# Reading a routed block's table entry once instead of twice, and in another place

## The chip, the cores and the metric

The kernel runs on one core of a Trainium2 chip. Its metric is the device time of one launch in microseconds (us); smaller is better. Engines are named as the profile names them: PE is TensorE (matmuls), PEld its weight loads, DVE is VectorE, ACT is ScalarE, POOL is GpSimd, SP is SyncE. A q behind a name (PEldq) marks an instruction that the engine's sequencer carries out by itself, such as reading a word of a table into a register.

## The reference

A stack of four layers works on `x`, 8 sequences of 112 tokens with 512 features. Each layer is a cross attention followed by a feed-forward part. In layers 0, 1 and 2 the feed-forward part is a mixture of 16 experts: a router picks 2, 4 and 6 experts for each of the 896 tokens. Cut to what matters (layer 1; layer 0 has `gelu` and biases, 2 experts and width 256, layer 2 has 6 experts):

```python
scores = jax.nn.softmax(x @ gate_w.T, axis=-1)
topk_w, topk_i = jax.lax.top_k(scores, K)
...
gact = jax.nn.silu(jnp.einsum('ech,ehi->eci', xg, w_gate))
mid = gact * jnp.einsum('ech,ehi->eci', xg, w_up)
eout = jnp.einsum('eci,eih->ech', mid, w_down) * wbuf[..., None]
```

Each expert thus multiplies only the tokens that were routed to it.

## The kernel before

Stages follow one another, with a barrier between them. A router stage sorts the tokens into blocks of 128 rows, each of one expert. It also writes `s.table`, a row of integers in SBUF: for block n, which of the two weight buffers holds its expert (0 or 1), and which counts the two semaphores of the loads must have reached before these weights may be used. These three numbers are the block's entry.

`routed_blocks_stage` then works through the blocks. The number of blocks is known only on the chip, so each engine runs a loop over pairs of blocks: `over_blocks` issues `first()` for block 0, then in each turn `step` for an odd block (`v` is 1) and for the even one behind it (`v` is 0), and `last()` for the last, odd block. In the profiled execution layer 0 has 22 blocks (10 turns of the loop), layer 1 has 32 (15 turns) and layer 2 has 50 (24 turns).

PE's share of a step n is, in this order: `turn_h(n - 1)` transposes the previous block's hidden rows (L1165), `gate_up(n)` multiplies block n's rows by the gate and the up weights (L1156), `turn_x(n + 1)` transposes the next block's rows (L1139), and `down(n - 1)` multiplies the previous block's hidden rows by the down weights (L1175).
The other engines have no part in the change. ACT copies the turned rows and applies the activation, DVE multiplies and copies, ACT also issues the stores, POOL gathers the rows of a later block, and SP loads the weights of expert e+2 into the buffer of expert e. SP's order is fixed: gate and up weights (L817, L818) and in layer 0 the bias rows (L776) once the old expert's last up product is done, then the down weights (L825, L827) once its last down product is done, then the next expert.

Of the kernel before, what the change touches and what calls it, by code (L numbers as in the profile page):

```python
# [746 lines left out]
def load_inc(layer):  # L747

    return 16 * (3 if layer == 0 else 2)
# [305 lines left out]
def routed_blocks_stage(nc, s, name, layer, top_k, ring, shared, width, func):  # L1055
# [10 lines left out]
    with ExitStack() as ctx:  # L1066
# [21 lines left out]
        def over_blocks(eng, first, step, last):  # L1088

            pairs = pairs_less_one(eng, s, top_k)  # L1090
            first()
            with eng.Fori(0, pairs) as i:
                step(i * 2 + 1, 1, i)
                step(i * 2 + 2, 0, i + 1)
            last(pairs * 2 + 1, 1, pairs)

        @block.sync
        def _(sp):
            with sp.Fori(1, E // 2) as i:
                for v in range(2):  # L1100

                    free_at = sp.value_load(s.table[0:1, bass.ds(i * 2 + (3 * MAX_BLOCKS + v), 1)], min_val=0,
                                            max_val=MAX_BLOCKS)
                    sp.wait_ge(u_done, free_at + 2)
                    ring.load_gate_up(sp, i * 2 + v, v)
                    if bias_rows is not None:
                        sp.wait_ge(h_done, free_at + 2)
                        ring.load_biases(sp, i * 2 + v, v)
                    sp.wait_ge(y_done, free_at + 2)  # L1110
                    ring.load_down(sp, i * 2 + v, v)
# [16 lines left out]
        @block.tensor  # L1128
        def _(pe):
            pe.sem_inc(tx_done, 2)  # L1130
            pe.sem_inc(u_done, 2)
            pe.sem_inc(th_done, 2)
            pe.sem_inc(y_done, 2)

            def turn_x(n, v, m):
                pe.wait_ge(xg_loaded[v], m * 16 + 16)
                pe.wait_ge(xT_copied, n + 1)
                for k in range(KD):
                    mm = pe.transpose(bank_x[:, k * BLK:(k + 1) * BLK], xg[:, v, k * 128:(k + 1) * 128], s.ident[:, :])  # L1139
                mm.then_inc(tx_done, 1)  # L1140

            def look_up(n):

                return (pe.value_load(s.table[0:1, bass.ds(n, 1)], min_val=0, max_val=1),  # L1144
                        [pe.value_load(s.table[0:1, bass.ds(n + (w + 1) * MAX_BLOCKS, 1)], min_val=1,  # L1145
                                       max_val=1 + load_inc(layer) * E // 2) for w in range(2)])

            def gate_up(n, v, m, entry):
                at, need = entry
                for w in range(2):  # L1150
                    pe.wait_ge(w_loaded[w], need[w])
                pe.wait_ge(xT_copied, n + 2)
                pe.wait_ge(h_done, n + 1)
                for w, bank, done in ((wg, bank_g[v], g_done), (wu, bank_u[v], u_done)):
                    for k in range(KD):
                        mm = pe.matmul(bank[:, 0:width], xT[:, v, k, :],  # L1156
                                       w[:, bass.ds(at, 1), k, :].rearrange("p o f -> p (o f)"),
                                       start=(k == 0), stop=(k == KD - 1))
                    mm.then_inc(done, 1)

            def turn_h(n, v, m):
                pe.wait_ge(h_done, n + 3)
                pe.wait_ge(hT_copied, n + 1)
                for c, (f0, fn) in enumerate(chunks):
                    mm = pe.transpose(bank_h[0:fn, c * BLK:(c + 1) * BLK], h[:, v, f0:f0 + fn], s.ident[:, :])  # L1165
                mm.then_inc(th_done, 1)

            def down(n, v, m, entry):
                at, need = entry
                for w in range(2):  # L1170
                    pe.wait_ge(d_loaded[w], need[w])
                pe.wait_ge(hT_copied, n + 2)
                pe.wait_ge(y_copied, n + 1)
                for c, (f0, fn) in enumerate(chunks):
                    mm = pe.matmul(bank_y[v][:, :], hT[0:fn, v, c, :],  # L1175
                                   wd[0:fn, bass.ds(at, 1), c, :].rearrange("p o f -> p (o f)"),
                                   start=(c == 0), stop=(c == FC - 1))
                mm.then_inc(y_done, 1)

            def first():  # L1180
                turn_x(0, 0, 0)
                gate_up(0, 0, 0, look_up(0))
                turn_x(1, 1, 0)

            def step(n, v, m):

                now, before = look_up(n), look_up(n - 1)
                turn_h(n - 1, 1 - v, m)
                gate_up(n, v, m, now)
                turn_x(n + 1, 1 - v, m + v)  # L1190
                down(n - 1, 1 - v, m, before)

            def last(n, v, m):
                now, before = look_up(n), look_up(n - 1)
                turn_h(n - 1, 1 - v, m)
                gate_up(n, v, m, now)
                down(n - 1, 1 - v, m, before)
                turn_h(n, v, m)
                down(n, v, m, now)

            over_blocks(pe, first, step, last)

        @block.scalar
# [1634 lines left out]
```

## Time and profile before

| what | value |
|---|---|
| median of 3 runs | 2488.05 us (2482.48 to 2490.73) |
| the profiled execution's own time | 2491.34 us |
| its span | 2489.5 us |
| mean granted TensorE clock | 0.965 |
| PE busy | 2293.0 us, 92% of the span |
| PEld busy | 1374.3 us, 55% |
| DVE busy | 985.5 us, 40% |
| ACT busy | 712.7 us, 29% |
| POOL busy | 371.7 us, 15% |

The span runs from the first to the last instruction of the program, and the execution's time is 1.8 us more.
### The profile page before, as it was taken

The page shows a single profiled execution, that of the slowest core. Times are in us where ns is not written, and L with a number is a line of the kernel's source. Part 1 is how long each engine was busy: PE and PEld are TensorE (multiplying, and loading weights), DVE is VectorE, ACT ScalarE, POOL GpSimd, SP SyncE. Part 2 cuts the span into 40 slices and gives each one's busy share as a digit, 9 for nine tenths or more (in the row PEclk, how much of TensorE's full clock was granted, in tenths as well). Part 3 has the DMA queues.
Part 4 walks back from the last instruction along what each step waited for, and adds up shares of the span by engine and source line. Part 5 has one row for each costly group of instructions (what it writes and reads, how often), then busy time and mean ns, then how long its engine had stood idle before and what let it go on. Part 6 is the DMA issues. An engine that isn't in the chain of part 4 may idle for free. (4 is left out here: it accounts for less than half of the span.)

```text
span 2489.5 us, 33488 instructions
## 1 busy us (share of the span) xinstructions
PE 2293.0 (92%) x9625; PEld 1374.3 (55%) x9626; DVE 985.5 (40%) x2515; ACT 712.7 (29%) x1666; POOL 371.7 (15%) x513
## 2 busy tenths in 40 slices
PE   7899999988888899998999998699999999789898
PEld 4444444444555566666455654255566555346587
DVE  5645455443334333345522223771222222602275
ACT  2445353630110566665011110211111110151221
POOL 6100000001122100000011114401111112500062
PEclk9999999998999999999999998799999999899999
DMA  9401010032774100002355654043444452551220
GB/s 344 121 1 35 0 35 0 0 115 71 247 235 132 30 18 10 10 14 69 115 178 190 203 164 161 26 161 107 135 145 159 146 166 81 177 190 41 88 89 30
DMA packets 169969, 263.71 MB, mean 106 GB/s; under 512 B 13135, under 2 KB 106703, under 8 KB 169374
## 3 DMA queue, kind: packets, MB, share of 16 engines
q1 hardware_dynamic: 139869, 186.06, 23.0%
q0 software_dynamic: 15040, 49.30, 6.7%
q10 hardware_dynamic: 14976, 27.27, 2.9%
q8 instruction: 49, 0.80, 0.1%
q14 instruction: 35, 0.28, 0.0%
HBM read 212.78 MB, written 49.81 MB: 105 GB/s over the span
## 5 line engine op out<-in xcount | busy, mean ns | idle before, releaser
L1175 PE MATMUL bank<-f2r_wd,f2b_hT 128*128 (+1 forms) x300 | 137.2, 593 | 1.4 <-DVE f2b_hT L1279 1.4
L1156 PE MATMUL bank<-f2r_wg,f2b_xT 128*128 x400 | 129.2, 467 | 2.0 <-issue 2.0
L1156 PE MATMUL bank<-f2r_wu,f2b_xT 128*128 x400 | 126.7, 459 | 0.0
L1266 DVE TENSOR_TENSOR f2b_h<-bank,f2b_acted 128x352 f32<-128x352 f32 x50 | 26.2, 524 | 202.7 <-PE bank L1156 202.7
L1613 PE MATMUL bank<-l0a_vo,l0a_zT 128*128 128x512 f32 x224 | 101.5, 596 | 3.2 <-DVE l0a_zT L1776 3.2
L1156 PEld LDWEIGHTS bank<-f2r_wu,f2b_xT 128*128 128x128 f32 x400 | 76.3, 191 | 42.6 <-issue 0.5
L1677 ACT ACTIVATE l0a_p<-l0a_p,l0a_low 112x375 f32<-112x375 f32 x128 | 77.2, 607 | 77.5 <-DVE l0a_low L1767 76.4
L1757 DVE CUSTOM_DVE_ANT_0 l0a_p<-bank,xn 112x375 f32<-112x375 f32 x128 | 70.3, 549 | 67.5 <-PE bank L1585 35.7
L1583 PE MATMUL bank<-l_kvcT,xnT 128*112 128x375 f32 x256 | 92.3, 482 | 5.0 <-ACT xnT L1706 5.0
L1951 PEld LDWEIGHTS bank<-l1w_v,ctxT 128*125 128x125 f32 x768 | 88.7, 188 | 8.4 <-issue 0.6
L2515 POOL TENSOR_SCALAR f_below<-l_raw,l_half 128x512 f32<-128x512 f32 x33 | 58.3, 1781 | 233.6 <-POOLq L300 200.0
L1156 PEld LDWEIGHTS bank<-f2r_wg,f2b_xT 128*128 128x128 f32 x400 | 73.1, 193 | 35.1 <-issue 4.0
L1175 PE MATMUL bank<-f1r_wd,f1b_hT 128*128 (+1 forms) x192 | 87.9, 593 | 1.4 <-DVE f1b_hT L1279 1.4
L1219 ACT ACTIVATE f2b_acted<-bank 128x352 f32<-128x352 f32 x50 | 23.2, 464 | 230.2 <-PE bank L1156 230.2
L1951 PE MATMUL bank<-l1w_v,ctxT 128*125 128x128 f32 x768 | 89.0, 273 | 0.0
L1940 PE MATMUL bank<-ctxT,l1w_k 128*128 128x375 f32 x256 | 86.5, 480 | 1.0 <-ACT l1a_pT L2068 1.0
L1156 PE MATMUL bank<-f1r_wg,f1b_xT 128*128 x256 | 83.4, 470 | 1.6 <-ACT f1b_xT L1212 1.3
L341 PE MATMUL bank<-ident,xn 128*128 128x128 f32 x168 | 33.7, 387 | 54.6 <-DVE xn L318 54.6
L1271 DVE COPY f2b_y<-bank 128x512 f32<-128x512 f32 x50 | 34.6, 691 | 123.3 <-PE bank L1175 123.3
L1156 PE MATMUL bank<-f1r_wu,f1b_xT 128*128 x256 | 81.0, 459 | 0.0
L1175 PEld LDWEIGHTS bank<-f2r_wd,f2b_hT 128*128 128x128 f32 (+1 forms) x300 | 53.3, 191 | 49.6 <-issue 49.4
L2530 PE MATMUL bank<-f_xr,f_tern 128*128 128x448 f32 x352 | 74.2, 371 | 7.0 <-DVE f_tern L2585 5.4
(408 smaller groups left out, 4347.8 us busy)
## 6 DMA issues: line engine op xcount, KB each, us to landing
slot_rows<-zeros SPq DMA_DIRECT2D x2, 7424.0 KB, 38.0
slot_rows<-f2b_y ACTq DMA_DIRECT2D x50, 256.0 KB, 3.5
f1r_wg<-in_l_wg SPq DMA_DIRECT2D x16, 704.0 KB, 4.3
f1r_wu<-in_l_wu SPq DMA_DIRECT2D x16, 704.0 KB, 5.8
f2r_wg<-in_l_wg SPq DMA_DIRECT2D x16, 704.0 KB, 4.3
f2r_wu<-in_l_wu SPq DMA_DIRECT2D x16, 704.0 KB, 5.7
xn<-in_l_w_ffn SPq DMA_DIRECT2D x11, 768.0 KB, 4.4
l_raw<-in_l_w_ffn SPq DMA_DIRECT2D x11, 768.0 KB, 4.5
```

The lines of the kernel that those rows point to most:

```text
L341: mm = pe.transpose(s.bank[b % 4][:, k * P:(k + 1) * P], s.xn[:, b, k * 128:(k + 1) * 128], s.ident[0:P, 0:P])
L1156: mm = pe.matmul(bank[:, 0:width], xT[:, v, k, :], w[:, bass.ds(at, 1), k, :].rearrange("p o f -> p (o f)"), start=(k == 0), stop=(k == KD ...
L1175: mm = pe.matmul(bank_y[v][:, :], hT[0:fn, v, c, :], wd[0:fn, bass.ds(at, 1), c, :].rearrange("p o f -> p (o f)"), start=(c == 0), stop=(c ...
L1271: dve.tensor_copy(y[:, v, :], bank_y[v][:, :]).then_inc(y_copied, 1)
L1583: pe.matmul(s.bank[j][0:TOK, 0:T], qT[:, j, toks], a.kvcT[:, keys], start=True, stop=False)
L1613: mm = pe.matmul(s.bank[7][:, :], zT[:, i % 2, j, :], vo[:, j, :], start=(j == 0), stop=(j == GH - 1))
L1677: act.activation(p[:, b % 2, j, :], p[:, b % 2, j, :], ACT.Exp, bias=low[:, b % 2, j:j + 1], scale=SCALE0, accum_out=total[:, b % 2, j:j + ...
L1757: dve.tensor_tensor_reduce(out=p[:, b % 2, j, :], in0=s.bank[j][0:TOK, 0:T], in1=a.mask[:, b, :], scale=1.0, scalar=-3.0e38, op0=ALU.add, ...
L1940: mm = pe.matmul(bank_k[:, 0:T], w.k[:, k, :], s.ctxT[:, k, b * T:(b + 1) * T], start=(k == 0), stop=(k == KD - 1))
L1951: mm = pe.matmul(bank_v[0:TT, t * VB:(t + 1) * VB], s.ctxT[:, k, b * T + t * TT:b * T + (t + 1) * TT], w.v[:, k, :], start=(k == 0), stop= ...
L2515: pool.tensor_scalar(below[:, i % 2, :], t.raw[:, c % RAWS, m, :], t.half[:, 3 + m:4 + m], None, ALU.is_lt).then_inc(below_done, 1)
L2530: mm = pe.matmul(s.bank[2 * (n % 2) + m][:, 0:HALF], tern[:, c % TERNS, m, k * 128:(k + 1) * 128], xr[:, part, k, halves(half)], start=(pa ...
```

## The change

In the loop, only the block's own entry is looked up at the head of a step. An odd block's entry is kept in a list of the building program, that is in the same registers, and serves the even step behind it for `down`. In an odd step the entry of the block before is looked up after `gate_up` and `turn_x` have been issued, ahead of `down`. In the last block it is looked up after `gate_up`.

```diff
+            of_odd = []
+
             def step(n, v, m):
 
-                now, before = look_up(n), look_up(n - 1)
+                now = look_up(n)
                 turn_h(n - 1, 1 - v, m)
                 gate_up(n, v, m, now)
                 turn_x(n + 1, 1 - v, m + v)
+                if v:
+                    of_odd.append(now)
+                    before = look_up(n - 1)
+                else:
+                    before = of_odd.pop()
                 down(n - 1, 1 - v, m, before)
 
             def last(n, v, m):
-                now, before = look_up(n), look_up(n - 1)
+                now = look_up(n)
                 turn_h(n - 1, 1 - v, m)
                 gate_up(n, v, m, now)
-                down(n - 1, 1 - v, m, before)
+                down(n - 1, 1 - v, m, look_up(n - 1))
```

On PE, in layer 0, at the head of the odd step (`f0b_h` are the hidden rows), rows with a minus stand before the change alone:

```order
 L1145 TENSOR_LOAD table
 L1145 ISA x2
-L1144 ISA
-L1144 TENSOR_LOAD table
-L1144 ISA x2
-L1145 ISA
-L1145 TENSOR_LOAD table
-L1145 ISA x3
-L1145 TENSOR_LOAD table
-L1145 ISA x2
 L1162 REGISTER_ALU
 L1165 MATMUL bank<-ident,f0b_h 128x128 x2
```

The second group of three loads is gone from ahead of the odd step's `turn_h`.

On PE, in the same step, between `turn_x` (L1139) and `down` (L1175; `f0r_wd` are the down weights), rows with a plus stand there after the change alone:

```order
 L1139 MATMUL bank<-ident,f0r_xg 128x128 x4
+L1144 ISA
+L1144 TENSOR_LOAD table
+L1144 ISA x2
+L1145 ISA
+L1145 TENSOR_LOAD table
+L1145 ISA x3
+L1145 TENSOR_LOAD table
+L1145 ISA x2
 L1175 ISA
 L1175 MATMUL bank<-f0r_wd,f0b_hT 128x512
```

The group that left the head of the odd step stands here now.

On PE, in layer 0, at the head of the even step:

```order
 L1145 TENSOR_LOAD table
 L1145 ISA x2
-L1144 TENSOR_LOAD table
-L1144 ISA x2
-L1145 TENSOR_LOAD table
-L1145 ISA x2
-L1145 TENSOR_LOAD table
-L1145 ISA x2
 L1162 REGISTER_ALU
 L1165 MATMUL bank<-ident,f0b_h 128x128 x2
```

Here the second group is gone and comes back nowhere. Layers 1 and 2 change in the same places. On the other four engines nothing moves.

## Rows read from the trace of the kernel before

**Rows 1.** Busy time by stage: routed blocks of layer 0, then of layer 2 (PE first, PEclk third last).
```profile
602.00:772.00 170.00, 142.73 (x568) 100.68 (x568) 50.30 (x108) 22.29 (x44) 28.60 (x61) 0.94 0.66 213
1686.00:2098.00 412.00, 407.11 (x1449) 244.02 (x1450) 86.42 (x199) 53.04 (x100) 65.38 (x145) 0.99 0.42 135
```

**Rows 2.** Waits, 602 to 772 us: who waited, for whom, total us, times, longest.
```profile
PE bank L1165 <- issue: 13.2, 11, 1.7
```

**Rows 3.** PE's loads on L1144: duration ns min/median/max, first and last start.
```profile
L1144 PEldq TENSOR_LOAD <-table x205: 296/300/1073, 604.0 to 2083.6; - x103
```

**Rows 4.** PE in order of time, layer 0, 697 to 723 us: start, length, [idle before].
```profile
702.29 1.99 PE L1156 MATMUL bank<-f0r_wg,f0b_xT 128*128 x8
...
706.28 1.88 PE L1175 MATMUL bank<-f0r_wd,f0b_hT 128*128 x4
...
708.57 1.99 PE L1156 MATMUL bank<-f0r_wg,f0b_xT 128*128 x8
...
715.54 0.41 PE L1165 MATMUL bank<-ident,f0b_h 128*128 128x128 f32 x2 [1.10 <-issue]
715.87 1.99 PE L1156 MATMUL bank<-f0r_wg,f0b_xT 128*128 x8
```

**Rows 5.** PE in order of time, layer 0, 645 to 681 us.
```profile
653.83 0.41 PE L1165 MATMUL bank<-ident,f0b_h 128*128 128x128 f32 x2 [1.29 <-issue]
655.95 1.99 PE L1156 MATMUL bank<-f0r_wg,f0b_xT 128*128 x8 [1.71 <-issue]
...
669.41 0.41 PE L1165 MATMUL bank<-ident,f0b_h 128*128 128x128 f32 x2 [1.25 <-issue]
672.33 3.77 PE L1156 MATMUL bank<-f0r_wg,f0b_xT 128*128 x8 [2.52 <-issue]
...
678.98 1.88 PE L1175 MATMUL bank<-f0r_wd,f0b_hT 128*128 x4
...
680.91 0.38 PE L1156 MATMUL bank<-f0r_wg,f0b_xT 128*128 x1
```

**Rows 6.** Layer 0, PE's sequencer by line: branch, L1162, first loads, L1172.
```profile
L1092 PEldq COMPARE_BRANCH  x1: 208/208/208, 682.6 to 682.6; - x1
...
L1162 PEldq ALU_OP  x2: 32/34/36, 688.1 to 694.4; - x2
...
L1144 PEldq TENSOR_LOAD <-table x2: 297/302/308, 690.3 to 692.5; - x2
...
L1172 PEldq EVENT_SEMAPHORE  x1: 51/51/51, 689.7 to 689.7; - x1
```

**Rows 7.** PE in order of time, layer 0, 681 to 697 us.
```profile
684.81 1.88 PE L1175 MATMUL bank<-f0r_wd,f0b_hT 128*128 x4
...
692.61 1.88 PE L1175 MATMUL bank<-f0r_wd,f0b_hT 128*128 x4
```

**Rows 8.** Layer 2: the sequencer ahead of `down`, and PE's start of it.
```profile
L1172 PEldq EVENT_SEMAPHORE  x1: 51/51/51, 1829.2 to 1829.2; - x1
...
1833.26 2.74 PE L1175 MATMUL bank<-f2r_wd,f2b_hT 128*128 x6
```

**Rows 9.** PE in order of time, layer 0, 721 to 760 us.
```profile
729.36 0.41 PE L1165 MATMUL bank<-ident,f0b_h 128*128 128x128 f32 x2 [1.28 <-issue]
732.54 3.56 PE L1156 MATMUL bank<-f0r_wg,f0b_xT 128*128 x8 [2.78 <-DMA f0r_bias_rows<-in_l_bias_rows]
...
747.58 0.41 PE L1165 MATMUL bank<-ident,f0b_h 128*128 128x128 f32 x2 [1.70 <-issue]
750.08 3.77 PE L1156 MATMUL bank<-f0r_wg,f0b_xT 128*128 x8 [2.10 <-DMA f0r_bias_rows<-in_l_bias_rows]
```

**Rows 10.** SP's DMA issues, 720 to 733 us.
```profile
721.77 0.35 SPq L825 DMA_DIRECT2D f0r_wd<-in_l_wd  x1
...
723.87 0.39 SPq L817 DMA_DIRECT2D f0r_wg<-in_l_wg  x1
```

**Rows 11.** PE in order of time, layer 0, 617 to 642 us.
```profile
619.01 0.41 PE L1165 MATMUL bank<-ident,f0b_h 128*128 128x128 f32 x2 [0.17 <-issue]
```

## The prediction

> **What bounds the kernel now.** I read the busy time by stage first, since the change touches three stages only: the routed blocks of layers 0, 1 and 2. In layer 2 PE is busy 407.11 of 412 us, in layer 0 only 142.73 of 170 us [rows 1]. So PE bounds layer 2, and layer 1 is read the same way; anything taken from PE's sequencer there is worth nothing. In layer 0 something holds PE back. The waits name it: before `turn_h` (L1165) PE stands 13.2 us in 11 places, ended by "issue", which means that no other engine released it [rows 2]. The work was ready and the sequencer had not sent it.
>
> PE's order of time shows the rhythm. From one `gate_up` to the next is 6.28 us in one step (702.29 to 708.57) and 7.30 us in the following one (708.57 to 715.87), which holds a stop of 1.10 us [rows 4]. A step without a stop would be 3.99 us from `gate_up` to `down` (702.29 to 706.28) [rows 4] and 1.93 us from `down` to the next `gate_up` (678.98 to 680.91) [rows 5]: 5.92 us. So odd steps lose about 1.4 us and even ones 0.36.
>
> The sequencer's own rows say why. Each step has two groups of three look-ups at its head, and then L1162, the first instruction of `turn_h`. From one L1162 to the next the sequencer takes 694.4 - 688.1 = 6.3 us, the same as the array's 6.28, and the loads of two groups fill most of that: the first group begins at 690.3 and the second at 692.5, so the first takes 2.2 us, and the second 694.4 - 692.5 = 1.9 us [rows 6]. The array follows the sequencer here: a pair of blocks takes 6.28 + 7.30 = 13.6 us, where the array's own work is 2 x 5.92 = 11.84.
>
> **The change, part by part.**
>
> *The even step's second group goes.* That is 1.9 us of the sequencer per pair: 13.6 - 1.9 = 11.7 us, about the array's 11.84. In layer 0 the two are then level.
>
> *The odd step's second group leaves the place ahead of `turn_h`.* The best row for this is the step at 682.6 us, where the array had just had no stop. The branch is issued at 682.6 and L1162 at 688.1 [rows 6], 5.5 us, while PE finishes the `down` before it at 684.81 + 1.88 = 686.69 [rows 7]. Without 2.2 us L1162 comes at 685.9, and the transposes 0.2 us later, at 686.1: 0.6 us early. The stop in front of odd steps goes.
>
> *The same group now stands ahead of `down`.* The sequencer is at L1172, the first wait of `down`, at 689.7 [rows 6], and PE begins `down` at 692.61 [rows 7]: 2.9 us of cover. The group takes 2.2 and the rest of the issue about 0.3, so 0.4 us is left; the cover is `gate_up` and `turn_x` in the array. In layer 2 the cover is 4.05 us (1829.2 to 1833.26) [rows 8], so 1.5 us is left. In both I take zero, the value of the rows of this place. The bounds are 0 and, in layer 0, one load per group as slow as the longest on L1144, 1.07 us where the median is 0.30 [rows 3]: 0.77 against a margin of 0.4 is 0.4 late, 2.4 us over six pairs. A gain here is excluded, since these loads have no place of their own in the array.
>
> *The even step's `turn_h` keeps its small loss.* Between the odd `turn_h` and the even one stand two groups, as before, only parted by `down`. I leave its 0.36 us. At the other end it goes altogether, since the sequencer now comes early into the odd step.
>
> *The last block:* three loads go from its head to behind `gate_up`. In layer 0 this is one more odd step; in layers 1 and 2 it is covered as above.
>
> *Which stops can be cashed.* Ten of the eleven places are odd steps. Behind four of these stops PE stands again at once, in front of `gate_up`: 1.29 then 1.71, 1.25 then 2.52 [rows 5], 1.28 then 2.78, 1.70 then 2.10 us [rows 9]. There it waits for an expert's weights, and the releaser of the last two is the bias rows' DMA, the last piece of such a load. When this load starts is set by an earlier `down`: SP issues the down weights at 721.77 as the array ends a `down`, and only then the next gate weights, at 723.87 [rows 10]; the block that needs them starts at 732.54 [rows 9]. Taking a stop of PE out of this stretch moves neither end of it. The wait grows by what the stop gives. So these four, 1.29 + 1.25 + 1.28 + 1.70 = 5.52 us, are not cashed.
>
> The eleventh place of 13.2 us is an even step's 0.17 [rows 11]. What is left for the six free odd stops is 13.2 - 5.5 - 0.2 = 7.5 us. A printed stop is short of the real loss, since it is counted from a modelled end: 1.10 printed is 7.30 - 5.92 = 1.38 lost, 0.28 more. Six times 0.28 is 1.7.
>
> **The sum.** 7.5 + 1.7 = 9.2 us gained in layer 0, nothing in layers 1 and 2, nothing elsewhere. Bounds: 7.5 if the 0.28 stays behind (5.1 with the 2.4 above), and 9.2 + 4 x 0.36 = 10.6 if the loss of the even steps goes too, of which four lie outside the stretches of weights. The profiled execution is 2491.34 us, its span 2489.5. It would become 2482.1. That execution lies 3.3 us above the median of the runs, 2488.05, and the gain is taken from the median: 2488.05 - 9.2, or 2479 us.
>
> A rule on the sequencer's lead bears on the 0.36. In the step at 682.6 the sequencer had nothing to wait for, yet it was only 686.69 - 682.6 = 4.1 us ahead of the end of its own last product, less than one step of 5.92 [rows 6, 7]. The Trainium skill (Advanced Engine Details and Errata, "Engine Queue Depths") gives the engine a queue of 64, which, read as matmuls, is an estimated lead of two steps; by it the levelled sequencer would never run dry and the gain would be 10.6. The row's 4.1 us says the lead is shorter, so 9.2 stands.
>
> **The rivals.**
>
> *One more fall of the clock (0.17).* The waits for weights grow in one piece where two pieces stood. Behind three of the four, `gate_up` ran at the lower of the two clock levels, 1.2 GHz instead of 2.4, for a while: its first half took 3.77, 3.56 and 3.77 us against 1.99 [rows 5, 9], and layer 0's mean granted clock is 0.94 where layer 2 has 0.99 [rows 1]. Behind the stop of 1.29 + 1.71 it kept 1.99 [rows 5]. If the fourth falls as well, by the row of 672.33: 6.65 us from `gate_up` to `down` (to 678.98) [rows 5] against 3.99 [rows 4], so 2.7 us go: a gain of 6.5, 2481.6 us. For it speaks that the total idle there, 3.0 us, is not far from the 3.8 to 4.1 of the others; against it, that this total doesn't grow. The Trainium skill (TensorE: Matmul & The Clock Gate, "HAM oscillation — how this bites in real kernels") says that short bursts of matmuls between DMA waits keep falling back to the low clock; the three rows agree, and by the rule the fourth would join them.
>
> *The early odd step is late in half the cases (0.17).* The 0.6 us ahead of `turn_h` shrinks when the first load behind the branch is slow; the longest L1144 is 1.07 us [rows 3] and a step where it is slow keeps part of its stop. With half of each free stop left: 4.6 us gained, 2483.5 us.
>
> *Nothing limits at the weights (0.07).* If SP's loads start earlier by as much as PE does, the four other stops are cashed too: 5.5 + 4 x 0.28 = 6.6 more, 2472.3 us. Against it stands that the stretch begins with a `down` and holds nothing that moves.
>
> *Even steps gain as well (0.05):* 10.6 us gained, 2477.4 us, as above; the sequencer's 11.7 against the array's 11.84 speaks for it, the short lead against it.
>
> *Slower (0.04): the moved group misses its cover.* It stands in mid-step in all 49 odd steps of the three loops, and layers 1 and 2 have nothing to gain that would pay for it. It decides from the point where a group takes over 3.7 us in layers 1 and 2 (4.05 less 0.3), as with three loads of 1.07 instead of 0.30: 2.2 + 2.3 = 4.5 us, 0.75 late in 39 steps, 29 us, and 1.9 late in ten steps of layer 0, 19 us; less 9.2, some 39 us slower, 2527 us. Against it: the median of L1144 is 0.30 us, and the long ones are those behind a branch as far as the rows of the two groups show, since both at 690.3 and 692.5 took 0.3 [rows 6].
>
> **How the numbers follow.** The forecast has 0.50. A difference of 0.3%, 7.5 us, is about what a measurement of this kernel can tell from no change. The forecast's 9.2 is just over it, and medians of three runs out of a spread of 8 us can fall on either side: of its 0.50 I count 0.36 as faster. Of the clock's 0.17 some 0.05, of the late step's 0.17 some 0.02, and all of the 0.07 and the 0.05: 0.55 faster. Slower is 0.04, and 0.41 is left for no difference. The range: the bounds 7.5 and 10.6 make 2477 to 2481, the clock and the late step reach to 2484, and the scatter of a median adds 3 to 4 us on either side: 2473 to 2488. That leaves the slower case, half of the one at 2472 and the tails of the scatter outside.
>
> **What would show it.** In the changed kernel's waits for layer 0, "issue" before L1165 falls from 13.2 us to under 2, and the steps that had 1.1 to 1.3 us in front of `turn_h` have none. The waits in front of `gate_up` for weights grow from 1.71, 2.52, 2.78 and 2.10 to about 3.0 to 4.1. The loads on L1144 and L1145 are 49 x 3 = 147 fewer. No new wait stands before `down` (L1175) in any layer, and the stretches of layers 1 and 2 are as long as before within 0.5 us. The step that would make the prediction wrong first is the one on the four stretches of weights: if the waits there stay as they were, the gain is 6.6 us larger; next the cover of 0.4 us before `down` in layer 0.

## The result and the profile after

| | before | after |
|---|---|---|
| median of 20 runs | 2490.31 us | 2480.65 us |
| lowest to highest | 2482.15 to 2494.59 | 2478.08 to 2489.74 |
| span of the profiled execution | 2489.5 us | 2479.3 us |
| PE busy | 2293.0 us | 2289.8 us |
| mean granted TensorE clock | 0.965 | 0.965 |

The ratio of after to before is 0.9972, 95% interval 0.9964 to 0.9981: 0.28% or 7.0 us faster, with 4.7 to 9.0 us inside the interval. The interval leaves out 1, so the gain is real, and it lies right at the 0.3% bound of the prediction. The two medians of the table lie 9.7 us apart and the two averages (2489.4 and 2481.5 us) 7.8, so the gain is known to about 2 us and no closer; the argument below rests on steps of the traces and not on this number. Forecast were 9.2 us and 2479 us.

The busy time by stage of the changed kernel, columns as in [rows 1], for the routed blocks of layers 0, 1 and 2:

```profile
601.00:763.00 162.00, 141.49 (x572) 102.07 (x572) 50.93 (x109) 22.29 (x44) 28.51 (x60) 0.94 0.69 225
1225.00:1491.00 266.00, 262.39 (x928) 156.71 (x928) 55.13 (x128) 33.94 (x64) 40.81 (x90) 0.99 0.54 174
1674.00:2087.00 413.00, 407.82 (x1450) 244.06 (x1450) 86.75 (x200) 53.04 (x100) 65.39 (x145) 0.99 0.41 135
```

From the stage's first to its last matmul layer 0 now takes 161.7 us, and took 171.4. Layers 1 and 2 take 265.6 and 411.4 us in both kernels. The change thus works in layer 0 alone. The waits of the changed kernel there, 600 to 764 us, PE's rows (us in total, times, longest):

```profile
PE bank L1156 <- issue: 7.3, 2, 4.8
PE bank L1156 <- DMA f0r_bias_rows<-in_l_bias_rows: 6.7, 2, 4.0
PE bank L1165 <- issue: 2.9, 6, 0.7
...
PE bank L1175 <- DVE f0b_hT L1284: 1.3, 1, 1.3
```

In front of `turn_h` (L1165) 13.2 us [rows 2] have become 2.9, where the prediction had under 2, and the places are others: all six are even steps. PE in order of time, changed kernel, columns as in [rows 4]:

```profile
695.33 0.38 PE L1165 MATMUL bank<-ident,f0b_h 128*128 128x128 f32 x2
695.54 1.89 PE L1156 MATMUL bank<-f0r_wg,f0b_xT 128*128 x8
...
699.44 1.88 PE L1175 MATMUL bank<-f0r_wd,f0b_hT 128*128 x4
701.71 0.41 PE L1165 MATMUL bank<-ident,f0b_h 128*128 128x128 f32 x2 [0.39 <-issue]
702.04 1.99 PE L1156 MATMUL bank<-f0r_wg,f0b_xT 128*128 x8
...
707.75 0.38 PE L1165 MATMUL bank<-ident,f0b_h 128*128 128x128 f32 x2
707.97 1.89 PE L1156 MATMUL bank<-f0r_wg,f0b_xT 128*128 x8
```

The sequencer's rows by line of the even step in it, 693.5 to 702 us, columns as in [rows 3]:

```profile
L1162 PEldq ALU_OP  x2: 32/34/36, 693.7 to 701.5; - x2
...
L1144 PEldq TENSOR_LOAD <-table x2: 298/302/306, 696.1 to 699.3; - x2
...
L1145 PEldq TENSOR_LOAD <-table x4: 298/301/802, 696.9 to 700.8; - x4
```

The odd steps (turn_h at 695.33 and 707.75) have no stop; the even one at 701.71 has. Between two `gate_up`s lie 702.04 - 695.54 = 6.50 us for the even step and 707.97 - 702.04 = 5.93 for the odd one. In [rows 4] it was 6.28 and 7.30. I call this distance a step's length from here on. Among the loads of the two groups of look-ups ahead of the even `turn_h`, one load took 0.80 us instead of 0.30. The step that failed hangs on this row.

Adding up the 21 steps of layer 0 in both traces accounts for 9.6 of the 9.7 us. A stretch of weights is a run of four steps in which PE waits for an expert's weights, and the steps outside are called free:

| steps of layer 0 | forecast | found |
|---|---|---|
| six free odd steps | -9.2 | -9.1 (44.5 to 35.4 us) |
| six free even steps | 0 | +1.9 (37.9 to 39.9 us) |
| first step | 0 | +0.4 |
| first stretch of weights (4 steps) | 0 | +0.1 |
| second stretch of weights (4 steps) | 0 | -2.9 |

The second profile of each kernel (below) shows that the last two rows scatter by 2 to 3 us and the first two don't.

### The profile page after: what moved, and what is told of

Same layout as the page of the kernel before. It is cut to its first block and busy times, and to the rows that moved or that the text cites. A ratio compares the mean times of both kernels' runs of the same rounds, so it can differ in the third digit from the quotient of the medians.

```text
span 2479.3 us, 33047 instructions
## 1 busy us (share of the span) xinstructions
PE 2289.8 (92%) x9625; PEld 1375.4 (55%) x9626; DVE 984.9 (40%) x2515; ACT 712.6 (29%) x1666; POOL 373.2 (15%) x513
## 5 line engine op out<-in xcount | busy, mean ns | idle before, releaser
L1175 PE MATMUL bank<-f2r_wd,f2b_hT 128*128 (+1 forms) x300 | 137.2, 593 | 1.4 <-DVE f2b_hT L1286 1.4
L1156 PE MATMUL bank<-f2r_wg,f2b_xT 128*128 x400 | 129.2, 467 | 2.1 <-issue 2.1
L1156 PE MATMUL bank<-f2r_wu,f2b_xT 128*128 x400 | 126.7, 459 | 0.0
L1156 PEld LDWEIGHTS bank<-f2r_wu,f2b_xT 128*128 128x128 f32 x400 | 76.3, 191 | 42.6 <-issue 0.5
L1156 PEld LDWEIGHTS bank<-f2r_wg,f2b_xT 128*128 128x128 f32 x400 | 73.1, 193 | 35.1 <-issue 4.0
L1175 PE MATMUL bank<-f1r_wd,f1b_hT 128*128 (+1 forms) x192 | 87.9, 593 | 1.4 <-DVE f1b_hT L1286 1.4
L1156 PE MATMUL bank<-f1r_wg,f1b_xT 128*128 x256 | 83.5, 470 | 1.7 <-ACT f1b_xT L1219 1.4
L1156 PE MATMUL bank<-f1r_wu,f1b_xT 128*128 x256 | 81.0, 459 | 0.0
L1175 PEld LDWEIGHTS bank<-f2r_wd,f2b_hT 128*128 128x128 f32 (+1 forms) x300 | 53.3, 191 | 49.6 <-issue 49.4
```

What stands on the lines that cost most here:

```text
L1156: mm = pe.matmul(bank[:, 0:width], xT[:, v, k, :], w[:, bass.ds(at, 1), k, :].rearrange("p o f -> p (o f)"), start=(k == 0), stop=(k == KD ...
L1175: mm = pe.matmul(bank_y[v][:, :], hT[0:fn, v, c, :], wd[0:fn, bass.ds(at, 1), c, :].rearrange("p o f -> p (o f)"), start=(c == 0), stop=(c ...
```

## The experiments

The edits are shown against the changed kernel unless a line says otherwise, and are cut. In the table of each kernel "groups" counts look-up groups of three loads that stand between the odd step's `turn_h` and the even one's, and between the even one's and the odd one's. The step lengths are those of free steps, the stage lengths run from first to last matmul.

| kernel | groups | even step | odd step | layer 0 | 1 | 2 | ratio to before |
|---|---|---|---|---|---|---|---|
| before | 2, 2 | 6.3 | 7.3 to 7.7 | 171.4 | 265.6 | 411.4 | 1 |
| keeps only | 1, 2 | 5.93 | 7.3 to 7.7 | 168.9 | 265.5 | 411.2 | 1.0015 |
| after | 2, 1 | 6.5 to 6.9 | 5.8 to 5.9 | 161.7 | 265.6 | 411.4 | 0.9972 |
| each once | 1, 1 | 5.8 to 5.9 | 5.83 | 160.9 | 265.5 | 410.4 | 0.9967 |
| moves only | 3, 1 | 8.4 to 8.7 | 5.9 to 7.6 | 178.5 | 278.4 | 427.1 | 1.0154 |
| moved twice | 3, 1 | 8.3 to 8.7 | 5.93 | 178.0 | 277.6 | 428.9 | 1.0129 |

### The kept registers alone

```diff
 now = look_up(n)
+before = look_up(n - 1) if v else of_odd.pop()
 turn_h(n - 1, 1 - v, m)
...
-    before = look_up(n - 1)
-else:
-    before = of_odd.pop()
```

> One part alone: the even step uses the odd block's registers, but the odd step still looks up its neighbour's entry at its head. Theory A (what costs is the burst of look-ups at the head of a step against a lead of 4.1 us): the odd steps' stops of 1.1 to 1.7 us stay, since the branch and two groups still take 5.5 us; the even steps lose nothing (one group of 2.2 us). Layer 0's routed stage goes from 171.4 us to about 169.5, the kernel gains about 2 us (ratio 0.9992). Theory B (what costs is the sequencer's total work per pair, 13.6 us against the array's 11.8): taking 1.9 us from it is all that is needed, the stage comes to about 162 as in the changed kernel, ratio 0.997.

Measured: 1.0015, 1.0006 to 1.0024. PE's waits before `turn_h` in layer 0 (600 to 780 us):

```profile
PE bank L1165 <- issue: 15.3, 10, 1.7
```

One of these stops in PE's order of time:

```profile
704.21 0.41 PE L1165 MATMUL bank<-ident,f0b_h 128*128 128x128 f32 x2 [1.62 <-issue]
```

And the loads on L1144 in the 10 us before it, of which one is slow:

```profile
L1144 PEldq TENSOR_LOAD <-table x2: 309/630/950, 698.9 to 701.8; - x2
```

The even steps lose nothing any more (5.93 us), and the odd ones lose as much as before or more. What stops the array there is the burst of two groups and a branch ahead of the odd `turn_h`, not the mean load of the sequencer over the pair. The free odd steps inside the loop take 7.73, 7.29, 7.72, 7.71 and 7.71 us, and the first load behind their branch is 0.63, 0.22, 0.67, 0.65 and 0.64 us over 0.30: each is 7.07 us plus that excess, within 0.03.

The stage is 2.5 us shorter in the trace, and yet the whole is 0.15% longer, where the expectation had 0.08% shorter. In the trace layer 0 begins 2.6 us later than in that of before, but its start says little: it lies 3.2 us apart in the two profiles of the changed kernel (601.4 and 604.6 us), and nothing was changed ahead of it. Why the whole is longer isn't explained.

### The move alone

```diff
 now = look_up(n)
+before = None if v else look_up(n - 1)
...
 if v:
-    of_odd.append(now)
     before = look_up(n - 1)
-else:
-    before = of_odd.pop()
```

> The other part alone: the odd step looks up its neighbour between turn_x and down, the even step still looks up both at its head. Theory A with the sequencer's total as a second limit: odd stops go, but three groups (2.2 + 2.2 + 1.9 us) now stand between the odd and the even turn_h, and the pair stays at 13.6 us; stops of about 1.5 to 2 us appear in front of the even steps. Stage of layer 0 about 171, ratio 1.000. Theory C (position alone gives the gain): stage about 162, ratio 0.997. Layers 1 and 2: three groups and a slow load are 6.8 us plus 2 us of issue against a step of 8.08 us in the array and a lead of 5.5; no stop there.

Measured: 1.0154, 1.0138 to 1.0170, 2524.1 us, some 36 us slower, which neither theory had. PE's waits before `turn_h`, first in layer 0 (600 to 780 us), then in layer 2 (1704 to 2132):

```profile
PE bank L1165 <- issue: 25.5, 10, 3.1
...
PE bank L1165 <- issue: 10.4, 24, 0.7
```

PE in order of time in layer 2:

```profile
1837.82 2.74 PE L1175 MATMUL bank<-f2r_wd,f2b_hT 128*128 x6
1840.78 0.52 PE L1165 MATMUL bank<-ident,f2b_h 128*128 128x128 f32 x3 [0.22 <-issue]
```

Undisturbed, `turn_h` comes 2.58 us after `down` in layer 2; here it is 2.96, and 3.17 in the median of the even steps. The median even step of layer 2 is 8.74 us where it was 8.08, and that of layer 1 is 8.85 where it was 8.08. So layers 1 and 2, where PE had seemed safe, can carry two groups between the two `turn_h`s and not three. The moved group is free only because the even step's group is gone.

### The moved group twice

```diff
 if v:
     of_odd.append(now)
+    look_up(n - 1)
     before = look_up(n - 1)
```

> The changed kernel with the moved group of three look-ups issued twice ahead of the odd step's down (the second result is unused). Between the odd turn_h and the even one there are then three groups, as in the kernel that moved only. If what counts is the number of groups between the two turn_h, this one is as slow: layer 1 near 278, layer 2 near 427, layer 0 near 178 us, 1.015. If what counts is the place right ahead of down, down itself is late by a whole group, since the cover of 2.9 to 4.05 us holds one group of 2.2 but not two of 4.4: 0.35 us late or more in 39 steps of layers 1 and 2 and 1.5 in ten of layer 0 at down, and the even turn_h late behind it: 1.02 or more, with waits printed before L1175 in all three layers.

Measured: 1.0129, 1.0105 to 1.0154. Stages of 178.0, 277.6 and 428.9 us were 178, 278 and 427 in the expectation of the first theory. In layer 2, PE in order of time:

```profile
1835.63 0.60 PE L1139 MATMUL bank<-ident,f2r_xg 128*128 128x128 f32 x4
1836.34 2.84 PE L1175 MATMUL bank<-f2r_wd,f2b_hT 128*128 x6
1839.10 0.52 PE L1165 MATMUL bank<-ident,f2b_h 128*128 128x128 f32 x3
```

`down` starts 0.71 us after `turn_x` where 0.44 is usual, 0.27 late, and `turn_h` is 0.18 later still. That is one of the mildest even steps: from `gate_up` to `down` they take 5.67 us in the median in layer 2 and 5.70 in layer 1, for 5.17. PE's waits before `down`, in layer 0 (600 to 780 us) and in layer 2 (1700 to 2130):

```profile
PE bank L1175 <- issue: 11.7, 8, 1.6
...
PE bank L1175 <- issue: 2.8, 8, 0.4
```

So each theory was right in a part. The times of the stages are those of the first one: the length of a step follows the number of groups up to the even `turn_h`, wherever they stand. But the two groups don't fit the cover of `down` either: it is late by about 1.6 us in layer 0 and 0.5 in layers 1 and 2, and waits are printed before L1175 in all three layers, as the other theory had them. Its time of 1.02 or more didn't come, since the lateness at `down` is a part of that up to `turn_h` and not added to it.

### The change in layers 1 and 2 alone

```diff
 now = look_up(n)
+before = look_up(n - 1) if layer == 0 else None
...
-if v:
+if layer == 0:
+    pass
+elif v:
```

> The whole change in layers 1 and 2 only; layer 0 keeps both look-ups at the head of each step. If the gain comes from layer 0 alone, the ratio is 1.000 and the stages take 171, 265.6 and 411.4 us as before. If layers 1 and 2 have a part in it (their stages did not get shorter in the changed kernel's trace), the ratio would be below 0.999.

Measured: 1.0001, 0.9993 to 1.0010, with 265.3 and 411.2 us for the two stages, and 13.2 us of "issue" before L1165 in layer 0 as in [rows 2]. The gain of the change is that of layer 0.

### Each entry once

```diff
+kept = [pe.alloc_register(f"{name}_kept{k}") for k in range(3)]
...
-    before = look_up(n - 1)
+    before = recall()
...
+if not v:
+    keep(now)
```

The changed kernel still looks up an even block's entry twice. Here it too is kept, across the loop's turns, in three registers.

> Each entry is looked up once: the odd block's serves the even step as in the change, and the even block's is copied into three registers of its own that the next turn's odd step and the last block read (some 0.6 us of register moves per pair instead of 2.2 us of loads). Theory: in the changed kernel the even steps of layer 0 lose 0.56 to 1.0 us each, because two full groups stand between the odd and the even turn_h; here one does, and they lose nothing. About 4 us less than the changed kernel: stage of layer 0 about 157.5, ratio to before 0.9955. Rival: the even steps' loss is not the look-ups but the queue's short lead, then the stage stays at 161.7 and the ratio at 0.997.

Measured: 0.9967, 0.9957 to 0.9978. No "issue" stop stands before L1165 in layer 0 any more, and the free even steps take 5.83 us: compared with the changed kernel they give back 39.9 - 35.1 = 4.8 us. The stage is only 0.8 us shorter. PE's waits before `gate_up`, 600 to 780 us:

```profile
PE bank L1156 <- issue: 10.7, 3, 5.0
PE bank L1156 <- DMA f0r_bias_rows<-in_l_bias_rows: 8.0, 2, 4.1
```

One of the three "issue" waits isn't one for an expert in the loop, but stands before the stage's first `gate_up`:

```profile
605.89 3.48 PE L1156 MATMUL bank<-f0r_wg,f0b_xT 128*128 x8 [1.68 <-issue]
```

Without it 17.0 us are left, 3.0 more than the changed kernel's 14.0. The rest is the clock: the four falls behind these waits cost 8.3 us over 3.99 from `gate_up` to `down`, where those of the changed kernel cost 6.4 (see below). Together the two stretches of weights are 4.8 us longer, which takes back the 4.8.

Why the wait grows is seen in its two ends. It is preceded by the end of a `down`, which lets SP load, and ends when the load has landed. Between the two lie, at the four places:

| kernel | us from the end of that `down` to the `gate_up` | sum |
|---|---|---|
| before | 9.69, 10.51, 10.80, 10.09 | 41.1 |
| changed | 9.27, 10.83, 9.63, 10.12 | 39.9 |
| changed, second profile | 9.68, 11.57, 10.15, 10.06 | 41.5 |
| each once | 10.10, 11.04, 10.17, 9.92 | 41.2 |

With stops of the array inside or without, these lengths stay the same but for a scatter of up to 1.2 us a place. That misses the expectation (157.5 us and 0.9955; the time came out as its rival had it, though not for the rival's reason, since the even steps lose nothing) and supports the prediction's reading of these stretches. One thing weakens it: the second profile of the changed kernel has 164.1 us, so this one is 0.8 or 3.2 us shorter, depending on the profile that it is set against.

### Lighter loads of layer 0, under both kernels

```diff
-ring.load_gate_up(sp, i * 2 + v, v)
+ring.load_gate_up(sp, i * 2 + v, v, parts=1 if layer == 0 else KD)
...
-ring.load_biases(sp, i * 2 + v, v)
+ring.load_biases(sp, i * 2 + v, v, parts=1)
```

For the kernel before:

> The kernel before, but in layer 0 each later expert's load brings a quarter of the gate and up weights and half of the bias rows (the rest of the buffers keeps older experts' values, so the numbers after layer 0 are other ones, and the routing of layers 1 and 2 may be). Read is the length of layer 0's routed stage in the trace. If the four waits in front of gate_up are the loads' and nothing else, they go, the ten odd stops stay, and the stage takes 10 x 7.35 + 10 x 6.33 + about 15 for its two ends, 152 us, instead of 171.4.

For the changed kernel:

> The changed kernel with the same light loads in layer 0. Theory (four of ten stops were not cashed because an expert's weights arrive when they do): now all ten are, the odd steps take 5.93 us, the even ones 6.6, the stage 10 x 5.93 + 10 x 6.6 + 15.5 = 141 us, 11 us less than the light kernel before (9.7 in the full pair). Rival (the stops left at those four places are of another kind): the difference stays at 9.7 or less.

Measured: stages of 154.8 and 146.0 us (ratios 0.9943, 0.9922 to 0.9964, over three runs, and 0.9892, 0.9865 to 0.9918, over two). In the first kernel no wait for weights is left in the loop, so the four waits were those of the loads. In the second 1.6 us are left, in four places. The change is worth 8.8 us in the stage instead of the expected 11, which is the rival's side of the bound of 9.7. The four odd steps ahead of the former waits are shorter, from 7.37 + 7.58 + 7.45 + 7.37 = 29.8 us to 6.42 + 6.35 + 6.69 + 6.07 = 25.5, but the four even steps behind them give that back: from 6.31 four times, 25.2 us, to 7.32 + 7.28 + 7.39 + 7.72 = 29.7. One of these places in PE's order of time, changed kernel with light loads:

```profile
647.59 1.99 PE L1156 MATMUL bank<-f0r_wg,f0b_xT 128*128 x8 [0.33 <-issue]
...
651.94 1.98 PE L1175 MATMUL bank<-f0r_wd,f0b_hT 128*128 x4 [0.19 <-issue]
654.58 0.41 PE L1165 MATMUL bank<-ident,f0b_h 128*128 128x128 f32 x2 [0.66 <-issue]
```

Here the moved group does miss its cover at `down`, by 0.2 to 0.3 us in three places. The likely reason, read from the order of events and not tested, is that the sequencer had just been held at a wait for weights and had no lead. The even step behind takes 7.3 us.

### The next expert's gate weights ahead of this one's down weights

What is left of layer 0's loss are the waits for weights. SP's order of issue was changed on top of the changed kernel, and on top of the one that looks up each entry once.

```diff
-            with sp.Fori(1, E // 2) as i:
+            load_gate(2, 0)
+            with sp.Fori(1, E // 2 - 1) as i:
                 for v in range(2):
...
-                    sp.wait_ge(y_done, free_at + 2)
-                    ring.load_down(sp, i * 2 + v, v)
+                    load_gate(i * 2 + v + 1, 1 - v)
+                    load_down_of(i * 2 + v, v)
```

> The changed kernel with SP's order turned: the gate and up weights (and bias rows) of expert e+1 are issued ahead of the down weights of expert e, so that they wait for an up product only and not for a down product besides. All bytes are loaded as before. Theory (the stretches of weights are bound by when the load may start): the load at 663.7 us in the trace of before could start 4 us earlier, the waits of 2.48, 4.78, 2.69 and 4.05 us in the changed kernel's trace shrink by up to 4 us each and the clock's falls behind them (some 1.7 us each) go with them: stage of layer 0 from 161.7 to 146 to 150 us, ratio to before 0.991 to 0.993. Rival (DMA bandwidth bounds those stretches): waits and stage stay, ratio 0.997.

> Both: each entry looked up once, and SP's gate weights first. Theory: what the single look-up gained in the even steps (0.6 us each) and lost again in the stretches of weights is now kept: 5 us less than the kernel with gate weights first alone: stage 142 to 146 us, ratio 0.989 to 0.991. Rival: the stretches of weights take it again, ratio as that kernel.

Measured: 0.9893 (0.9875 to 0.9910), stage 143.8 us, and 0.9888 (0.9871 to 0.9904), 2462.08 us, stage 140.4 us. Both beat the kernel before and the changed one, and the first one is better than its expectation (146 to 150 us, 0.991 to 0.993). The two don't differ by more than their intervals: 1.2 us in the medians and 3.4 in the stage, where 5 us were expected, so whether the gain of the single look-up is now kept stays open. In these two, lines 1150, 1167, 1176 and 1186 are `turn_x`, `gate_up`, `turn_h` and `down`. SP's issues in the changed kernel:

```profile
648.40 0.34 SPq L825 DMA_DIRECT2D f0r_wd<-in_l_wd  x1
...
650.51 0.39 SPq L817 DMA_DIRECT2D f0r_wg<-in_l_wg  x1
```

The up product of that block had ended at 646.2 us. The same issue of SP with the other order:

```profile
645.30 0.38 SPq L817 DMA_DIRECT2D f0r_wg<-in_l_wg  x1
```

PE's waits with the other order, 600 to 780 us:

```profile
PE bank L1176 <- issue: 2.0, 4, 0.5
PE bank L1167 <- issue: 1.7, 2, 1.0
...
PE bank L1167 <- DMA f0r_bias_rows<-in_l_bias_rows: 0.9, 1, 0.9
```

The gate load is issued 0.2 us after the end of the up product (645.1) instead of 4.3, and of 14.0 us of waits 2.6 are left. All bytes are still loaded, so the waits came from the moment when the loads might start. That isn't the only way to be rid of them: loads of fewer bytes, above, did it too.

This kernel also holds even steps without a slow load. Such a step in PE's order of time:

```profile
685.60 1.89 PE L1167 MATMUL bank<-f0r_wg,f0b_xT 128*128 x8
...
691.28 0.41 PE L1176 MATMUL bank<-ident,f0b_h 128*128 128x128 f32 x2
691.62 1.99 PE L1167 MATMUL bank<-f0r_wg,f0b_xT 128*128 x8
```

The sequencer's loads of that step, 684 to 692.5 us (L1155 and L1156 are `look_up` here):

```profile
L1155 PEldq TENSOR_LOAD <-table x2: 302/306/309, 686.1 to 688.9; - x2
...
L1156 PEldq TENSOR_LOAD <-table x4: 298/303/311, 686.9 to 690.4; - x4
```

691.62 - 685.60 = 6.02 us with six loads of 0.30 us. Against it the changed kernel's step of 6.50 with one of 0.80. Set beside each other, step length and the excess of its slow load over 0.30 us:

| free even steps of | length us, excess us |
|---|---|
| this kernel | 6.04, 0; 6.03, 0; 6.17, 0.15; 6.02, 0 |
| changed, light loads | 6.03, 0; 6.01, 0; 6.09, 0.08; 6.16, 0.14; 6.01, 0 |
| changed | 6.63, 0.62; 6.48, 0.48; 6.50, 0.50; 6.63, 0.62 |
| changed, second profile | 6.61, 0.58; 6.25, 0.21; 6.61, 0.58; 6.54, 0.50 |

The length is 6.02 us plus the excess, within 0.03, in all of these. Only the first even step (6.67 and 6.73 with no slow load) and the one right behind the first stretch of weights (6.93 and 6.92 with 0.63 and 0.62) are longer, and that isn't explained.

### Both kernels profiled once more

> The kernel before, profiled once more, to see how much a stage's length repeats. Expected: the routed stage of layer 0 at 171.4 us within 2, its odd steps at 7.30 to 7.36 and its even ones at 6.28 to 6.33, layers 1 and 2 at 265.6 and 411.4 within 0.5. If the length of layer 0 strays by more than 2 us, the difference is in the stretches where weights are waited for, not in the free steps.

> The changed kernel, profiled once more. My theory says that the even steps' new loss (6.5 to 6.7 us a step instead of 6.3) is a property of the program: it comes back in the same six steps, 1.9 us within 0.4 in sum, and the free odd steps are 5.93 again. The rival says that it is scatter of a single execution (slow loads that fall by chance): then the six steps differ from the first profile by more than 0.15 us each, in either direction.

Measured: 169.3 us for layer 0 before, 164.1 after, a difference of 5.2 where the first pair had 9.7; the mean is 7.45, beside the 7.0 of the medians. PE's waits in layer 0 of the second profile of the changed kernel:

```profile
PE bank L1156 <- issue: 10.3, 3, 5.5
PE bank L1156 <- DMA f0r_bias_rows<-in_l_bias_rows: 7.3, 2, 4.0
...
PE bank L1165 <- issue: 2.5, 5, 0.7
```

The six odd steps fell again from 44.6 to 35.4 us, and the six even ones rose from 38.0 to 39.7. Five of the six even steps agree within 0.11 us with the first profile; the sixth, 6.25 for 6.48, had a slow load of 0.51 instead of 0.78. The rest of the difference is in the two stretches of weights: together 71.1 and 69.0 us before, 68.3 and 71.3 after. The stage before strayed by 2.1 us, just over the 2 expected, and did so in the stretches. Layers 1 and 2 repeat within 0.2 us after, and within 1.1 before.

## Why the prediction was right, and where it wasn't

**The free odd steps: right.** The forecast was 7.5 + 1.7 = 9.2 us over six steps; the two pairs of profiles show 9.1 and 9.2. The step taken as unstopped, 5.92 us, is 5.93 in the trace.

**The four stops ahead of weights aren't cashed: right.** The waits there are 2.48, 4.78, 2.69 and 4.05 us, 14.0 in sum where they were 9.1: longer by 4.9, near the 5.52 of the stops. In the second pair of profiles they are longer by 7.5 (8.4 to 16.0). Singly they lie outside the 3.0 to 4.1 that were forecast for each. The two stretches together take 71.1 and 69.0 us before, 68.3 and 71.3 after, the same but for their scatter. The kernel with each entry looked up once is the test: 4.8 us more given in the even steps came back as 3.0 us more of waiting and 2.0 us more at the lower clock, and the time from the `down` that lets the load start to the `gate_up` that needs it stayed at 9.3 to 11.6 us in all of these kernels. What the prediction did not see is that these stops aren't to be had even with light loads, where the even steps behind take 4.5 us for the 4.3 gained.

**The moved group costs nothing at `down`: right in this kernel.** No new wait stands before L1175: the 1.3 us there are the last block's, which waits for its own hidden rows, and the kernel before has them too. With less to wait for at the weights it appears, 0.2 to 0.3 us in three places.

**"The even step's `turn_h` keeps its small loss": wrong. This is the step that failed.** It was priced at no change, because two groups stood there as before. Instead the six steps lost 1.9 and 1.7 us more, which is most of the distance between the 9.2 forecast and the 7.0 measured. Two things happened to it. The two groups by themselves take less from the step than before, 6.02 us for 6.3. And a load among them is slow. In the kernel before the slow load was the first one behind the branch, in the odd steps, 1.07 us at most [rows 3]. In five of the six free even steps of the changed kernel there is one between the odd `turn_h` and the even one, where it takes 0.78 to 0.93 us. The one behind the branch can be slow besides, up to 0.99 us in the free odd steps, and costs nothing there any more. The prediction had seen the slow load, called it bound to the branch, and put it as a bound at `down` only. It costs nothing there; it is paid at the next `turn_h`, one for one. The row to be read was the lead of the sequencer up to `turn_h`: it passes L1162 at 693.7, but starts the moved group only at 696.1. The array would be done with `down` and free for the next `turn_h` at about 701.2, 5.83 us after the `turn_h` at 695.33 as in steps without a stop. But two groups of 2.2, a slow load's 0.5 and the issue of `down` between them last until 701.5, when L1162 is passed. The first even step has no slow load and takes 6.67 us for 6.38; why is open, and so is why a load is slow at all.

**The rule on queues.** The prediction read a lead of 4.1 us, less than a step, and took the even steps to gain nothing; they lost, with a lead of 5.1 us by the changed kernel's rows, still less than a step of 5.92. The Trainium skill (Advanced Engine Details and Errata, "Engine Queue Depths") gives TensorE a depth of 64, and, read as an estimated lead of two steps, this would have made the gain 10.6 us; the traces disagree with that reading.

**The clock: a rival half come true.** In the changed kernel all four waits are followed by the lower level, 1.2 GHz:

```profile
651.06 2.89 PE L1156 MATMUL bank<-f0r_wg,f0b_xT 128*128 x8 [2.48 <-issue]
...
656.74 1.88 PE L1175 MATMUL bank<-f0r_wd,f0b_hT 128*128 x4
...
669.45 3.47 PE L1156 MATMUL bank<-f0r_wg,f0b_xT 128*128 x8 [4.78 <-issue]
...
723.38 3.52 PE L1156 MATMUL bank<-f0r_wg,f0b_xT 128*128 x8 [2.69 <-DMA f0r_bias_rows<-in_l_bias_rows]
...
741.06 3.50 PE L1156 MATMUL bank<-f0r_wg,f0b_xT 128*128 x8 [4.05 <-DMA f0r_bias_rows<-in_l_bias_rows]
```

The first one had kept 1.99 us and now takes 5.68 us from `gate_up` to `down` for 3.99. But the four together cost 1.69 + 1.48 + 1.69 + 1.51 = 6.4 us over the undisturbed 3.99, where the three of before cost 2.66 + 1.58 + 3.03 = 7.3. In the second profiles, where again all four fall after the change and three before, it is 7.5 us after and 5.9 before. The granted clock of the stage is 0.94 in the first profile of both. The rival's mechanism came, its price of 2.7 us did not: on average of the two pairs the falls cost 0.3 us more. With SP's other order the waits shrink to 1.0 us at most, and the stage's granted clock in that kernel is 0.98 (601 to 746 us). The Trainium skill (TensorE: Matmul & The Clock Gate, "HAM oscillation — how this bites in real kernels") says that bursts between DMA waits keep falling back to the low clock; these rows agree.

**Slower (0.04): it didn't come, and it had a second place.** The prediction gave layers 1 and 2 a margin of 1.5 us at `down`. The kernel with the moved group twice bears that out: with 2.2 us more `down` is 0.5 us late, so about 1.7 were left; in layer 0 it is about 1.6 late, so 0.6 were left where 0.4 was forecast. What the prediction missed is that the even `turn_h` has a margin of its own. The kernels with three groups lose 12 to 13 us in layer 1 and 16 to 18 in layer 2. There, two groups of which one has a slow load are 2.2 + 2.2 + 0.6 = 5.0 us and fit; with a third of 2.2 the step is 0.7 us late. By this estimate about 6.5 us fit, and 1.5 were left, and only since the even step's group had gone. Had it stayed, the change would have cost 36 us.

## What to carry to other kernels

Count what an engine's sequencer has to do between two points at which the array must be fed, with the slowest single load in it, and not only in front of the instruction that the moved work now precedes. Work that is moved off a crowded place can be too much elsewhere: here it fitted only because something else left there. And where an engine stops twice in a row, the first is worth something only if the second doesn't end at a moment that is set elsewhere; here it was set by the order in which loads are issued, and issuing the gate and up loads ahead of the down loads gave about 20 us more than the change itself.

## What the hardware showed beyond that

- A read of one table word into a register of PE's sequencer takes 0.30 us, and in layer 0 one or two reads in most turns of the loop take more, up to 1.13. Which one it is changes with the program: before, always the first behind the branch in layer 0 (mean of ten 0.81); after, in layers 1 and 2, the second load of the moved group (means 0.86 and 0.70), where before there was none above 0.50. In the kernel with SP's other order the longest of layer 0 is 0.53. Why such reads are slow was not settled.
- A group of three reads takes 2.2 us of the sequencer, so 0.7 us or so a word with its address arithmetic.
- Three groups for two cost 0.7 to 0.8 us in an even step of layers 1 and 2, but in layer 0 about 2 us: there the array's work between the two `turn_h`s is 5.8 us, and in layers 1 and 2 it is 8.1.
